# A GRU layer on a graph: the state product of the message steps as plain fp32 instead of three fp32r parts

### Which function is being tuned?

```python
h = features
for _ in range(3):
    t = einsum('nd,kod->kno', h, W_et) + b_et[:, None, :]   # 4 edge types
    a = segment_sum(t[etypes, src], dst)                    # messages, summed by target
    gi, gh = a @ W_ih.T + b_ih, h @ W_hh.T + b_hh
    r = sigmoid(gi_r + gh_r); z = sigmoid(gi_z + gh_z)
    n = tanh(gi_n + r * gh_n)
    h = (1 - z) * n + z * h
gate = sigmoid(concat([h, features]) @ i_w.T + i_b)
return gate * (h @ j_w.T + j_b)
```

### What does the change do?

TensorE takes the own state and the fp32 weights directly. The rounded copy on ScalarE, the subtraction on GpSimd or VectorE, their semaphores and two of the four part tiles go; `own` waits for the state itself. The sum's products keep their parts.

```diff
-                if t < STEPS - 1:
-                    step_own_low(pool, p, t, 0)
...
-                    if t < STEPS - 1 and i >= 1:
-                        step_own_low(pool, p, t, i)
-                    elif t == STEPS - 1 and i >= 2:
+                    if t == STEPS - 1 and i >= 2:
                         put_rows(i - 2, i % 2)
...
-                        if not last:
-                            step_own_low(dve, v, t, i + 1)
...
-                    if not last:
-                        own_highs(i + 1)
...
                 def own(i):
 
-                    pe.wait_ge(b_own_high, i + (c + 1))
+                    if t:
+                        pe.wait_ge(b_h_kept, i + (c - ET + 1))
+                    else:
+                        pe.wait_ge(a_feat, i + 1)
                     for k, used in enumerate((b_r, b_z, b_m1)):
                         need(pe, used, i + c)
-                        bank_ap = banks[2 + k][:, 0:T]
-                        m.matmul(bank_ap, Whh_part[:, 0, k, :], own_high, start=True, stop=False)
-                        m.matmul(bank_ap, Whh_part[:, 1, k, :], own_high, start=False, stop=False)
-                        if k == 0:
-                            pe.wait_ge(b_own_low, i + (c + 1))
-                        ins = m.matmul(bank_ap, Whh_part[:, 0, k, :], own_low, start=False, stop=(k == 2))
+                        ins = m.matmul(banks[2 + k][:, 0:T], Whh[:, k, :], state[:, all_of(i)], start=True, stop=(k == 2))
                     ins.then_inc(b_own_mm, 1)
```

More of the change, by code:

```diff
@@ L155, in gnn_kernel @@
                 nc.sbuf_tensor("step_parts", [128, 4, T], part) as step_parts:
-            own_high, own_low, sum_high, sum_low = (step_parts[:, i, :] for i in range(4))
+            sum_high, sum_low = (step_parts[:, i, :] for i in range(2))
         work = sb("work", [128, WORK])
@@ L368, in gnn_kernel @@
         b_sum = sem("b_sum")
-        b_own_high = sem("b_own_high")
-        b_own_low = sem("b_own_low")
         b_sum_high = sem("b_sum_high")
@@ L435, in gnn_kernel @@
         assert sum(len(c) for c in TABLE_AT.values()) == TB
[L437 to L441, removed]
         n_weights = 20
@@ L1158, in step @@
                         residual(i - 1, 1 - b)
-                if t == STEPS - 1:
-                    step_own_low(dve, v, t, 0)
                 mask(0, 0)
@@ L1318, in relu_of @@
                     a.activation(RG[:], banks[0][:, 0:T], ACT.Relu).then_inc(b_relu, 1)
[L1320 to L1327, removed]
                 def sum_highs(i, b):
@@ L1378, in _ @@
                     act.wait_ge(b_open, 1)
-                own_highs(0)
                 if t == 0:
```

### Where does the old version spend its time?

One profiled execution on the slowest core, in us unless ns is written; L12 is line 12 of the kernel. 1 busy time (PEld: TensorE's weight loads), 2 busy tenths in 40 slices (PEclk: granted clock), 3 DMA queues, 4 the chain that ended last, 5 costly groups with the idle time before them and its releaser, 6 DMA issues. The chain is left out here.

```text
span 2495.4 us, 36063 instructions
## 1 busy us (share of the span) xinstructions
PE 2200.6 (88%) x7534; PEld 1248.0 (50%) x7534; DVE 1768.2 (71%) x3112; ACT 1479.9 (59%) x2603; POOL 1617.5 (65%) x1478
## 2 busy tenths in 40 slices
PE   6999999999999999999946666579997998888886
PEld 3554555555555555555523333346664665555544
DVE  5666665666676666667638888869997997666665
ACT  5777777777778777877826656635552444222222
POOL 3336675667667666766458888568857774666765
PEclk9999999999999999999966676789998999999998
DMA  4446545444444444444334444412221222112221
GB/s 120 127 140 118 122 124 143 131 123 131 140 131 120 144 131 128 128 140 132 107 90 130 135 131 132 114 47 60 58 51 49 59 59 53 41 45 52 51 55 41
DMA packets 263790, 251.76 MB, mean 101 GB/s; under 512 B 67112, under 2 KB 203329, under 8 KB 263738
## 3 DMA queue, kind: packets, MB, share of 16 engines
q1 hardware_dynamic: 203490, 206.22, 29.1%
q0 software_dynamic: 59200, 44.60, 8.2%
q10 hardware_dynamic: 1048, 0.40, 0.1%
HBM read 84.79 MB, written 166.80 MB: 101 GB/s over the span
## 5 line engine op out<-in xcount | busy, mean ns | idle before, releaser
L733 POOL TENSOR_TENSOR arena<-arena 128x500 f32<-128x500 f32 x300 | 374.1, 1249 | 375.3 <-ACT arena L1213 353.9
L805 POOL DMA_INDIRECT work<-h_rows,h_idx x300 | 398.7, 1329 | 102.5 <-issue 85.7
L943 DVE SCALAR_TENSOR_TENSOR bank<-bank,bias_h,arena 128x500 f32<-128x500 f32 x300 | 223.2, 744 | 202.2 <-PE bank L1454 196.8
L1447 PE MATMUL bank<-arena,Whh 128*128 128x500 f32 x600 | 303.9, 588 | 1.4 <-DVE edge_cols L894 0.9
L1454 PE MATMUL bank<-arena,Whh 128*128 128x500 f32 x600 | 301.5, 584 | 2.9 <-DVE arena L958 2.9
L1452 PE MATMUL bank<-arena,Whh 128*128 128x500 f32 x600 | 301.3, 584 | 0.0
L1562 PE MATMUL bank<-work,Wet 128*128 128x500 f32 x600 | 264.9, 584 | 6.3 <-DVE work L1086 6.3
L1208 ACT ACTIVATE arena<-bank,bias_g 128x500 f32<-128x500 f32 x300 | 203.5, 678 | 111.5 <-PE bank L1447 111.2
L1423 PEld LDWEIGHTS bank<-ident,arena 128*125 128x125 f32 x1200 | 177.9, 188 | 144.0 <-issue 134.4
L1213 ACT ACTIVATE arena<-bank,bias_g 128x500 f32<-128x500 f32 x300 | 203.3, 678 | 65.5 <-PE bank L1452 43.0
L958 DVE TENSOR_TENSOR arena<-arena,bank 128x500 f32<-128x500 f32 x300 | 202.4, 675 | 52.2 <-POOL arena L733 43.9
(11 more groups left out here) (188 smaller groups left out, 4718.8 us busy)
## 6 DMA issues: line engine op xcount, KB each, us to landing
h_rows<-arena SPq DMA_DIRECT2D x100, 448.0 KB
h_rows<-arena SPq DMA_DIRECT2D x200, 224.0 KB
arena<-in_x SPq DMA_DIRECT2D x100, 224.0 KB
out<-arena SPq DMA_DIRECT2D x100, 224.0 KB
h_rows<-work SPq DMA_DIRECT2D x75, 224.0 KB
work<-slot_type SPq DMA_DIRECT2D x25, 250.0 KB, 4.2
work<-slot_dst SPq DMA_DIRECT2D x24, 250.5 KB, 3.6
h_rows<-zero_rows SPq DMA_DIRECT2D x25, 224.0 KB
```

The costliest lines, as they stand in the source:

```text
L733: p.tensor_tensor(Keep[:, l % 2, :], Zg[:, l % 2, :], Fd[:, par * LANES + l, :] if s == 0 else Hd[:, l, :], ALU.mult).then_inc(d_keep, 1)
L805: p.indirect_dma_start(HG[:, b, j * D:(j + 1) * D], None, h_rows[t], bass.IndirectOffsetOnAxis(ap=(h_idx if t else h0_idx)[:, k:k + 1], ax ...
L943: v.scalar_tensor_tensor(out=n_banks[q % 3], in0=n_banks[q % 3], scalar=bias_h[:, 2:3], in1=Rg[:, b, :], op0=ALU.add, op1=ALU.mult).then_i ...
L1447: m.matmul(r_bank, Whh[:, 0, :], state, start=True, stop=True).then_inc(d_mm, 1)
```

### How long did it take before?

| what | value |
|---|---|
| time, median of 3 runs | 2502.77 us |
| the profiled execution's own time / its span | 2497.24 us / 2495.4 us |
| mean granted TensorE clock | 0.928 |
| busy share: TensorE, VectorE, ScalarE, GpSimd | 88%, 71%, 59%, 65% |
| own products L1595 / L1596 / L1599, 225 each, busy | 103.8 / 95.6 / 94.5 us |
| GpSimd L441 (own low, steps 0 and 1), 50 of them | 69.0 us |
| TensorE idle in front of L1553, until a gather landed | 63.5 us, 40 times |
| GpSimd idle in front of L814 (output rows), until VectorE L1113 | 64.5 us |

### What was predicted before the run?

The prediction took TensorE to bound steps 0 and 1, with slack in step 2. Its terms, 22 - 2 + 9 = 29 us more, gave 2531 us, between 2510 and 2545 us in 8 cases of 10.

### Faster or slower?

Run time went up by 1.3%.

The changed kernel takes 2533.91 us (median of 4 runs, 2533.53 to 2536.19), the kernel before 2502.83 us (2502.18 to 2503.31): 31.1 us more (the quotient of the two medians is 1.0124); the estimate of the ratio is 1.0134, 95% interval 1.0121 to 1.0146. The profiled execution took 2533.53 us, its span is 2531.7 us.

A forecast was written before the change was run, and what follows sets the result against it.

The forecast's parts named there:

- Steps 0 and 1: TensorE never waits there: 0.46 us more work per tile, about 48 of 50 tiles in steady state, 22 us more.
- The copies and subtractions that go: ScalarE's copy and the subtraction on GpSimd or VectorE: neither sets the period where TensorE never waits.
- The start of step 0: First gather no longer stands behind a copy and a subtraction: about 2 us less.
- Step 2: Own product behind gather waits, at half clock on a loop: 0.5 to 1.0 us per second tile, 9 us in all.
- The other tiles: Step 2 tiles other than about every second one: they hide the extra work in the wait.
- The strongest way to the other side: Busier TensorE keeps full clock through step 2's waits: about 2.5 us back in each of 12 pairs, near 2493 us; faster: 0.06.

### Why the prediction came out right, and which term was mis-sized

The forecast was 2531 us, 29 us slower; measured were 2533.91 us, 31.1 us slower. The main cause is that three fp32 products cost TensorE more than the nine fp32r products that they replace, on an engine that sets the time: in steps 0 and 1 `own` takes 2.52 us instead of 2.13, and the period of a tile grows from 8.77 to 9.25 us.

*Steps 0 and 1: 22 us forecast, from 0.46 us more per tile and 48 tiles.* The size per tile was right, 0.48 us in the trace, but in part by luck. It had been read from four fp32 message products of the same shape, 3.45 us from the first start to the start of what follows. Their eight records start 0.42 us apart, which makes 3.36 us; the rest, 0.09 us, lies behind the last of them. `own` has no such rest: its six records take 2.52 us, 0.39 us more than the nine did and not 0.46. The other 0.08 us came from a place that the forecast had not named, the later start of `own` behind the turning of rows. The number of tiles was somewhat high: 9.3 and 10.3 us came in the two steps. The first and last tiles of a step are paced by other waits, and in step 0 seven late tiles of the kernel before had taken 8.80 to 8.98 us already. With plain products in these steps alone the kernel took 2516.64 us against 2497.09, 19.5 us more, the gain at the start of step 0 included.

*The copies and subtractions that go are worth nothing in these steps.* The forecast held that they don't set the period, although VectorE was busy for 59.00 of 60 us before; this was right, but for the seven late tiles of step 0: without the copies and subtractions these take 8.77 or 8.78 us, some 0.8 us less in all. Part of VectorE's share was one small operation stretched while GpSimd subtracted; in step 1 its mean was 1.16 us before and 0.53 us after. The timeline of the kernel before, one of the longest:

```profile
1704.05 1.58 DVE L1089 TENSOR_SCALAR work<-edge_bytes,part_type 12x500 bf16 x1
1704.07 1.27 POOL L441 TENSOR_TENSOR step_parts<-arena,step_parts 128x500 fp32r<-128x500 f32 x1
```

and of the kernel after, where nothing of GpSimd's but DMA issues is left in these steps:

```profile
1726.94 0.46 DVE L1077 TENSOR_SCALAR work<-edge_bytes,part_type 12x500 bf16 x1
```

The Trainium skill ("SBUF — State Buffer", section "SBUF: two separate sides") says that GpSimd and some VectorE operations take a shared pair of ports in turn, each for a whole instruction; the 1.58 us beside GpSimd's subtraction and the 0.46 us without it agree. With the copies and subtractions taken away alone, and the nine products kept on the first tile's parts, the kernel took 2498.29 us against 2497.09 (ratio 1.0005, interval 0.9995 to 1.0014).

*The start of step 0: 2 us less forecast, 1.2 us measured*, from 6.5 to 5.3 us between ScalarE's last copy of the attention and the first own product.

*Step 2: 9 us forecast, 13.5 us measured; this is the mis-sized term.* The way was as told: the own product of every second tile, behind a wait for gathered rows, runs at the half clock on a loop through the residual, the output rows and the next gathers. The other tiles hid theirs, as forecast: from the own product of such a tile to that of the next it is 15.8 us before and 15.9 after. What was too low is the price, 0.5 to 1.0 us per pair of tiles; the pair grew by 1.1 us. In the kernel before, the clock rose within the own product of about every other tile that waits, which then took 3.5 and not 3.9 us. In the timeline its products, at first 0.42 us apart, come 0.23 us apart at its end:

```profile
2261.73 0.62 PE L1596 MATMUL bank<-step_parts,Whh_part 128*128 128x500 f32 x1
2262.14 0.62 PE L1599 MATMUL bank<-step_parts,Whh_part 128*128 128x500 f32 x1
2262.56 0.58 PE L1595 MATMUL bank<-step_parts,Whh_part 128*128 128x500 f32 x1
2262.97 0.40 PE L1596 MATMUL bank<-step_parts,Whh_part 128*128 128x500 f32 x1
2263.21 0.39 PE L1599 MATMUL bank<-step_parts,Whh_part 128*128 128x500 f32 x1
2263.44 1.00 PE L1570 MATMUL bank<-work,Wi 128*128 128x500 f32 x2
```

After, the product stays at the half clock to its end, 5.15 us, in six of ten such tiles; its mean there grows from 3.70 to 4.84 us, and a pair from 29.0 to 30.1 us. The size is known only roughly: step 2 took 372.4, 374.8 and 374.5 us in the profiles of three kernels with the nine products and 385.9 and 386.0 us in those of two with plain ones, so that it lost 11 to 13.5 us. With plain products in step 2 alone the kernel took 2510.25 us against 2497.09, 13.2 us more (ratio 1.0054, interval 1.0037 to 1.0071). When TensorE was given small products to do in the waits, the granted clock stayed at 1.00, and plain products cost only 3.8 us more than parts in step 2; the two kernels with filled waits are 22.2 us apart. So about 9 of the 31 us hang on the half clock; this is an estimate, since the added products are work too.

The Trainium skill ("TensorE: Matmul & The Clock Gate", section "HAM oscillation — how this bites in real kernels") tells of a kernel whose array is throttled again in each wait for a DMA and begins every tile at the slow clock. The trace agrees for the tiles of step 2 that wait: a clock of 0.91 and 0.89 over pairs of tiles, and an own product of 5.15 us behind a wait beside 2.52 us without one.

*The strongest way to the other side, a busier TensorE that keeps its full clock in step 2 and ends near 2493 us, did not come.* The extra products stand behind the wait, not in it; only products put into the wait held the clock, and with these in it the changed kernel still took 14.0 us more than the kernel before.

One thing is left open. With plain products and the copies and subtractions still running, the kernel took 2537.43 us against 2497.09, 40.3 us more (ratio 1.016, interval 1.0143 to 1.0177). In step 2 it took 391.8 us, about 6 us more than with the change. So taking the copies and subtractions away gave back some time in step 2, for which the forecast had no term; that they are worth nothing is shown for steps 0 and 1 alone. Under the nine products, taking them away gave nothing in step 2 (374.5 us against 372.4). Why step 2 feels them in the one case only was not settled.

### What carries over to other kernels?

Before operand splitting is undone, compare the products from start to start in the same trace: here three fp32r products of 500 columns cost less than one fp32 product, so the copies and subtractions, on engines that TensorE hardly waited for in steps 0 and 1, were the cheap part. Work taken from such engines was worth nothing there, however busy they looked, and the 0.4 us more on the engine that paces the loop set the result. Where that engine waits for DMA in every round, price what stands right behind the wait at the half clock, and see whether the clock rises within it.

### What did the runs show of the hardware?

- At the full clock an fp32r product of 128x128 by 500 columns takes 0.226 us from start to start, an fp32 one 0.84 us (two records 0.42 us apart): 3.7 times as much, so three parts (0.68 us) are cheaper than one plain product. At the half clock nine fp32r products took 3.89 us and three fp32 ones 5.15 us.
- The first fp32 product of `own` behind the turning of rows starts 0.08 us later than an fp32r one did (0.79 us from the bias product instead of 0.71).
- Small products put into the waits for rows held the granted clock of step 2 at 1.00 instead of 0.91, and the kernel before became 8.2 us faster by them (ratio 0.9963, interval 0.9949 to 0.9977) although TensorE had more to do.
